# Expert rows go to a row per token and rank by plain scatter instead of being added to totals, and q and k of the second attention move back by a quarter of a group

### What is the reference?

```python
# attention a (causal, linear position bias): x [8, 512, 256], 16 heads of 16
x = x + attention_a(layernorm(x))
x = x + ffn(layernorm(x))
# attention b (scores times a decay, folded latent k and v), same shape
x = x + attention_b(layernorm(x))
x = x + ffn(layernorm(x))

def ffn(x):                                   # T = 4096 tokens, H = 256, I = 128, E = 32
    scores = sigmoid(x @ gate_weight.T)
    sfc = scores + e_score_correction_bias
    # the best 4 of 8 groups of experts by their largest sfc, then the best 6 experts in them
    topk_idx = top_k(masked_by_groups(sfc), 6)
    tw = scores[topk_idx]; tw = tw / (tw.sum(-1) + 1e-20) * 2.5
    for e in range(32):                       # c = weight of the token for expert e, 0 if not chosen
        o = (silu(x @ gate_e.T) * (x @ up_e.T)) @ down_e.T
        routed += c[:, None] * o
    return routed + shared_expert(x)
```

### What was edited?

Each expert row gets a row of its own in `ys`, at six times the token's number plus the rank of the expert among the token's chosen ones, and is written by a plain indirect DMA; the totals and their clearing go. `route` computes the rank by a scan and carries it in 32 more columns per row (`XW` from 292 to 320); VectorE copies the right column to `place` in `experts`, at a column read from a table into a register. Six parts instead of four are then added per token: for the first 512 tokens of attention b by loads and VectorE, for the others by accumulating DMAs, and in `finish` by VectorE in five buffers. In attention b the second half of q moves from quarter 2 to quarter 3 of group 0, and both halves of k from there to quarter 0 of group 1.

```diff
--- before.py
+++ after.py
-XROWS = E * CAP + P
-XW = D + E + 4
-NSUM = 4
-SROWS = B * L + P
+XROWS = E * CAP + 4 * P
+XW = D + 2 * E
+NSPARE = 4
+YROWS = B * L * TOPK + (E + NSPARE) * P
...
-            (0, 2): ([], [], [("q", 1)] if decayed else [("k", 0), ("k", 1)]),
-            (0, 3): ([], [], [("k", 0), ("k", 1)] if decayed else []),
-            (1, 0): ([("onT", 0)], [], []),
+            (0, 2): ([], [], [] if decayed else [("k", 0), ("k", 1)]),
+            (0, 3): ([], [], [("q", 1)] if decayed else []),
+            (1, 0): ([("onT", 0)], [], [("k", 0), ("k", 1)] if decayed else []),
...
+            if owed is not None:
+                for k, part in enumerate(first_parts):
+                    sp.dma_start(part, chosen_rows[:, 0:TB, k, :]).then_inc(first_in, 16)
...
-            def clear(n):
-
-                for total in cleared:
-                    nc.gpsimd.dma_start(total[bass.ds(n * L, L), :].rearrange("(t p) d -> p t d", p=P),
-                                        zrows[:].unsqueeze(1).broadcast_to([P, TB, D])).then_inc(clear_out, 16)
-
-            def collect(q, i):
-
-                wait_alone(pool, owed_in, 16 * (NSUM * q + i))
+            def collect(q, k):
+
+                wait_alone(pool, owed_in, 16 * (TOPK * (q - 1) + k))
                 nc.gpsimd.dma_start(x_res[:, bass.ds(q * TB, TB), :],
-                                    owed[i][bass.ds(q * L, L), :].rearrange("(t p) d -> p t d", p=P),
+                                    chosen_rows[:, bass.ds(q * TB, TB), k, :],
                                     accum_op=ALU.add).then_inc(owed_in, 16)
...
-                    if more and owed and g < 2:
+                    if more and owed is not None and g < 3:
                         collect(n + 2, 2 * g)
                         collect(n + 2, 2 * g + 1)
...
+            if owed is not None:
+                dve.wait_ge(first_in, 16 * TOPK)
+                for k, part in enumerate(first_parts):
+                    wait(dve, first_added, k)
+                    nc.vector.tensor_tensor(x_res[:, 0:TB, :], part, x_res[:, 0:TB, :], ALU.add).then_inc(first_added, 1)
+                dve.wait_ge(first_added, TOPK)
...
-            sp.dma_start(xs_dram[E * CAP:E * CAP + P, :], zrow[:]).then_inc(padded, 16)
+            for i in range(NSPARE):
+                sp.dma_start(xs_dram[E * CAP + i * P:E * CAP + (i + 1) * P, :], zrow[:, 1 + i, :]).then_inc(padded, 16)
...
-                    sp.dma_start(xs_dram[bass.ds(row, P), :], zrow[:]).then_inc(padded, 16)
+                    sp.dma_start(xs_dram[bass.ds(row, P), :], zrow[:, 0, :]).then_inc(padded, 16)
...
+                at(nc.vector.tensor_tensor_scan(rank[:].rearrange("p t e -> p (t e)"),
+                                                keep[:].rearrange("p t e -> p (t e)"),
+                                                mask[:].rearrange("p t e -> p (t e)"), 0.0, ALU.mult, ALU.add))
...
-                nc.vector.tensor_copy(xn[p][:, :, D + E:D + E + 1].bitcast(U32),
-                                      tok[:, bass.ds(n * TB, TB)].unsqueeze(2))
+                nc.vector.tensor_tensor(xn[p][:, :, D + E:XW], rank[:],
+                                        tok[:, bass.ds(n * TB, TB)].unsqueeze(2).broadcast_to([P, TB, E]), ALU.add)
...
-            def add_rows(s_, q, j):
-
+            def send(s_, q, j):
+
+                wait_alone(pool, place_ready, s_ + 1)
                 wait_alone(pool, y_ready, s_ + 1)
-                wait_alone(pool, y_out[(q - NSUM) % NB], summed(q - NSUM, j))
-                token = xt[q % NX][:, D + E:D + E + 1].bitcast(U32)
-                nc.gpsimd.indirect_dma_start(totals[q % NSUM], bass.IndirectOffsetOnAxis(ap=token, axis=0),
-                                             y[q % NB][:], None, compute_op=ALU.add).then_inc(y_out[q % NB], 16)
+                at = place[:, q % NX:q % NX + 1]
+                nc.gpsimd.indirect_dma_start(ys_dram, bass.IndirectOffsetOnAxis(ap=at, axis=0),
+                                             y[q % NB][:], None).then_inc(y_out[q % NB], 16)
...
+                nc.vector.tensor_copy(place[:, q % NX:q % NX + 1],
+                                      xt[q % NX][:, bass.ds(column + E, 1)]).then_inc(place_ready, 1)
...
+                    words(mybir.EngineType.DVE, 2, j, q, True, columns)
                     if not (first and q < 1):
                         turned(s_ - 1, q - 1)
-                    inner(s_, q)
+                    inner(s_, q, columns[q + QUAD])
...
             for q in range(B):
-                for i in range(NSUM):
-                    sp.dma_start(part[q][i][:], rows(totals[i], q)).then_inc(part_in[q], 16)
+                wait(sp, added, q - NR + 1)
+                sp.dma_start(part[q % NR][:], chosen_rows[:, q * TB:(q + 1) * TB]).then_inc(part_in[q % NR], 16)
...
-                x = x_res[:, q * TB:(q + 1) * TB, :]
-                dve.wait_ge(part_in[q], 16 * NSUM)
-                for i in range(NSUM):
-                    wait(dve, added, NSUM * q + i)
-                    nc.vector.tensor_tensor(x, part[q][i][:], x, ALU.add).then_inc(added, 1)
+                x, y = x_res[:, q * TB:(q + 1) * TB, :], part[q % NR]
+                dve.wait_ge(part_in[q % NR], 16 * (q // NR + 1))
+                nc.vector.tensor_tensor(y[:, :, 0:HALF, :], y[:, :, 0:HALF, :], y[:, :, HALF:TOPK, :],
+                                        ALU.add).then_inc(folded, 1)
+                dve.wait_ge(folded, HALF * q + 1)
+                for k in range(1, HALF):
+                    nc.vector.tensor_tensor(y[:, :, 0, :], y[:, :, 0, :], y[:, :, k, :], ALU.add).then_inc(folded, 1)
+                    dve.wait_ge(folded, HALF * q + k + 1)
+                nc.vector.tensor_tensor(x, y[:, :, 0, :], x, ALU.add).then_inc(added, 1)
```

More of the change, by code:

```diff
@@ L92, in attention @@
 def attention(nc, sem, decayed, x_res, ident, identb, maskb, w_dram, tab, qk_dram, m_dram,
-              cleared, owed=None, begin=None):
+              owed=None, begin=None):
     tag = "b" if decayed else "a"
@@ L296, in attention @@
         maxed = m_ready if decayed else p1_max
[L297 to L300, removed]
+        if owed is not None:
+            chosen_rows = owed[0:B * L * TOPK, :].rearrange("(t p k) d -> p t k d", p=P, k=TOPK)
+            spare = sb("spare", [P, TB, D])
+            first_parts = [pt[i][j][:].rearrange("p a (b d) -> p (a b) d", d=D) for i in range(2) for j in range(2)]
+            first_parts += [on[:], spare[:]]
+            first_in = s("first_in")
             owed_in = s("owed_in")
+            first_added = s("first_added")
         if begin:
@@ L457, in place_v @@
                                       ).then_inc(v_ready, 1)
-            def clear(n):
-                for total in cleared:
-                    nc.gpsimd.dma_start(total[bass.ds(n * L, L), :].rearrange("(t p) d -> p t d", p=P),
-                                        zrows[:].unsqueeze(1).broadcast_to([P, TB, D])).then_inc(clear_out, 16)
-            def collect(q, i):
-                wait_alone(pool, owed_in, 16 * (NSUM * q + i))
+            def collect(q, k):
+                wait_alone(pool, owed_in, 16 * (TOPK * (q - 1) + k))
                 nc.gpsimd.dma_start(x_res[:, bass.ds(q * TB, TB), :],
-                                    owed[i][bass.ds(q * L, L), :].rearrange("(t p) d -> p t d", p=P),
+                                    chosen_rows[:, bass.ds(q * TB, TB), k, :],
                                     accum_op=ALU.add).then_inc(owed_in, 16)
-            if owed:
-                for i in range(NSUM):
-                    collect(0, i)
             roots(0)
-            if owed:
-                for i in range(NSUM):
-                    collect(1, i)
+            if owed is not None:
+                for k in range(TOPK):
+                    collect(1, k)
             for g in range(G - 1):
                 place_v(0, g)
[L481 to L484, removed]
             def round_(n, more):
                 for g in range(G):
-                    if more and owed and g < 2:
+                    if more and owed is not None and g < 3:
                         collect(n + 2, 2 * g)
@@ L496, in round_ @@
                     roots(n + 2)
-                clear(n)
             roots(1)
@@ L504, in _ @@
             place_v(B - 1, G - 1)
-            clear(B - 1)
-            pool.wait_ge(clear_out, 16 * NSUM * (B + 1))
         @block.tensor
@@ L808, in variances @@
             def variances(n):
-                if owed:
-                    dve.wait_ge(owed_in, 16 * NSUM * (n + 1))
+                if owed is not None:
+                    wait(dve, owed_in, 16 * TOPK * n)
                 for i in range(TB):
@@ L974 @@
 TP = NSLOT // TQ
+assert TQ == NSPARE
 WE = DC * 2 * FI + D
@@ L1004, in route @@
         xn = [sb(f"rxn{i}", [P, TB, XW]) for i in range(2)]
-        tok = sb("rtok", [P, T + 1])
+        tok = sb("rtok", [P, T])
```

(89 more changed lines are left out.)

### Where does the old version spend its time?

The page is one execution under the profiler, slowest core; times in us unless marked ns, Lnnn a source line. Parts: engine busy times, 40 slices in busy tenths (PEclk is TensorE's granted clock), DMA queues, the critical chain, the costliest instruction groups (busy, mean ns, idle before and its releaser), DMA issues. The chain is left out here.

```text
span 3090.9 us, 55154 instructions
## 1 busy us (share of the span) xinstructions
PE 2448.8 (79%) x13700; PEld 1554.0 (50%) x13701; DVE 1525.5 (49%) x5243; ACT 1175.1 (38%) x2439; POOL 1224.6 (40%) x1044
## 2 busy tenths in 40 slices
PE   4999999956638999943799999999975654999990
PEld 2555555534326777731445554555543433676760
DVE  4566666544523444432566566656624441444445
ACT  2333433410004555540355555555530002555550
POOL 0000000037766888851011011000007775888880
PEclk7899999976769999975799999999987776999995
DMA  6354444363368999977565566555435337999988
GB/s 183 105 131 132 132 127 126 105 224 115 114 159 141 151 151 150 151 119 148 126 139 127 135 167 139 126 132 140 122 99 185 114 133 151 152 151 150 151 138 278
DMA packets 321821, 441.96 MB, mean 143 GB/s; under 512 B 34744, under 2 KB 234312, under 8 KB 321688
## 3 DMA queue, kind: packets, MB, share of 16 engines
q1 hardware_dynamic: 208032, 268.67, 33.8%
q0 software_dynamic: 109440, 167.57, 29.8%
q10 hardware_dynamic: 4224, 4.19, 0.4%
HBM read 223.08 MB, written 217.31 MB: 142 GB/s over the span
## 5 line engine op out<-in xcount | busy, mean ns | idle before, releaser
L1478 POOL DMA_INDIRECT total<-ey,ext x448 | 697.2, 1556 | 195.5 <-issue 116.2
L1506 PE MATMUL ebg<-w_exp,exT 128*128 x1792 | 480.9, 391 | 34.5 <-ACT exT L1548 20.5
L755 ACT ACTIVATE pt_b<-s_b,sfac_b 128x512 f32<-128x512 f32 (+3 forms) x512 | 379.9, 791 | 249.7 <-PE s_b L577 248.6
L867 DVE CUSTOM_DVE_ANT_0 r_b<-r_b,dwin_b 128x512 f32<-128x512 f32 x512 | 344.0, 716 | 227.4 <-PE r_b L554 227.2
L1103 POOL DMA_INDIRECT xs<-rxn,idx x384 | 371.3, 967 | 167.2 <-issue 114.1
L1506 PEld LDWEIGHTS ebg<-w_exp,exT 128*128 128x128 f32 x1792 | 303.5, 190 | 155.2 <-issue 102.3
L1557 ACT ACTIVATE ey<-eby,ext 128x256 f32<-128x256 f32 x448 | 212.7, 475 | 344.8 <-DMA total<-ey,ext 288.1
L867 DVE CUSTOM_DVE_ANT_0 r_a<-r_a,cwin_a 128x128 f32<-128x128 f32 (+3 forms) x512 | 238.6, 517 | 159.8 <-PE r_a L554 136.1
L1593 DVE COPY ehT<-ebh 128x128 f32<-128x128 f32 x448 | 130.8, 292 | 368.4 <-PE ebh L1513 367.6
L574 PE MATMUL s_b<-qst_b,kst_b 104*128 104x128 f32 (+3 forms) x1024 | 280.6, 368 | 35.6 <-ACT pt_b L755 31.8
L1518 PE MATMUL eby<-w_exp,ehT 128*128 x896 | 279.2, 393 | 0.8 <-issue 0.7
(11 more groups left out here) (209 smaller groups left out, 3623.3 us busy)
## 6 DMA issues: line engine op xcount, KB each, us to landing
ext<-xs SPq DMA_DIRECT2D x448, 146.0 KB
qst_b<-qk SPq DMA_DIRECT2D x128, 256.0 KB, 6.3
qst_a<-qk SPq DMA_DIRECT2D x64, 256.0 KB, 4.9
kst_a<-qk SPq DMA_DIRECT2D x64, 256.0 KB, 5.2
total<-zrows_a POOLq DMA_DIRECT2D x32, 512.0 KB, 5.3
w_exp<-in_gu SPq DMA_DIRECT2D x4, 4096.0 KB
x_res<-total POOLq DMA_DIRECT2D x32, 512.0 KB, 9.2
qk<-hi_b SPq DMA_DIRECT2D x64, 256.0 KB
```

The lines of the kernel that those rows point to most:

```text
L755: nc.scalar.activation(pt[d % 2][pair][:, :, q0:q1], sbank[pair][:, :, q0:q1], ACT.Exp, scale=sfac[:, f, kb:kb + 1] if decayed else 1.0).t ...
L867: nc.vector.tensor_tensor_reduce(out=bank[:, 0:cols], in0=bank[:, 0:cols], in1=other, scale=1.0, scalar=LOW, op0=ALU.mult if decayed else ...
L1478: nc.gpsimd.indirect_dma_start(totals[q % NSUM], bass.IndirectOffsetOnAxis(ap=token, axis=0), y[q % NB][:], None, compute_op=ALU.add).then ...
L1506: mm = nc.tensor.matmul(bg[q % 2][:, :], xT[q % 2][:, c, :], w_exp[:, bass.ds(w + c * 2 * FI, 2 * FI)], start=c == 0, stop=c == DC - 1)
```

### How long did it take before?

| | before |
|---|---|
| median of three runs | 3088.96 us (3086.18 to 3090.4) |
| profiled execution, its own time | 3092.47 us |
| span of its profile | 3090.9 us |
| busy PE, DVE, POOL, ACT | 2448.8, 1525.5, 1224.6, 1175.1 us |
| DMA | 441.96 MB, mean 143 GB/s |
| mean granted TensorE clock | 0.88 |

### What happened to the run time?

The edit saved 3.4% of the run time.

The changed kernel takes 2984.07 us (median of four runs, 2978.36 to 2987.1) against 3089.68 us before: ratio 0.9656, 95% interval 0.9638 to 0.9674, 105.6 us less. The prediction was 3067 us. The profiled execution has a span of 2985.4 us against 3090.9 us. Beside the first four experiments the kernel before ran nine times, once in a slow state (3982.84 us at a granted clock of 0.549), and the ratios leave that run out.

The account below looks back on a forecast made before the run. The prediction saw four stretches with different limits, the experts held by the accumulating DMA filling the DMA engines. Terms: -30 + 17 + 10 - 3 - 12 - 4 = -22, so 3067 us, 3035 to 3097 in 8 of 10 cases.

Parts of the forecast that it names:

- The experts' term: Experts: plain scatter instead of the accumulating DMA lets DMA fall below TensorE's pace; 15 us less per ffn, 30 in all.
- the cap: Experts: only TensorE's idle time can be won, at most 18 us in 193 tiles or 21 us per ffn.
- The rounds of attention b: Attention b: later q removes ScalarE's 4.45 us wait per round for stores; 2 us less per round, 12 in all.
- the discount: Rounds of attention b: stacks also come later, nearly when needed, so only 2 us per round of the 4.45 us wait.
- The start of attention b: Before attention b: parallel loads and six adds take some 20 us instead of 25.57, weights queue behind; 3 us less.
- Routing: Routing: rows in `xs` grow by a tenth and the scan lengthens VectorE's chain; 5 us more per ffn, 10 in all.
- the price of the zero rows: End of routing: zero rows, which hold everything there, grow by a tenth; part of the 5 us more per ffn.
- The finish: Finish: moves 29 MB instead of 21, 23 us more at the same rate; longer pieces save some, 17 us more.
- The clearing: Both attentions: the traffic of the cleared totals leaves; 4 us less.
- The feared way to a slower end: VectorE's table reads delay TensorE like the accumulation, later stacks eat attention b's gain, finish pays 23 us: about 3113 us; slower 0.17.

Follow-up runs that it names:

- the first four experiments: In the order told: changed kernel without the q and k move, 3006.24 us; kernel before with the move alone, 3053.62; with plain writes, 3029.63; with wider rows, 3077.90.

### Why was the prediction wrong?

The direction was right, the size was not: 22 us less were forecast, 105.6 us were measured. Two main causes make up most of it. The addition in the experts' indirect DMA cost 53 us over both ffns, because GpSimd needs 1.56 us to issue an adding DMA of 128 rows and 0.96 us for a plain one; with the addition alone taken out of the kernel before, the time fell by 58.8 us and each experts stage from 427 to 401 us. The move of q and k in attention b was worth some 30 us: alone it took 34.8 us off the kernel before, and with it alone undone the changed kernel took 3006.24 us, 22 us more.

**The experts' term (forecast 30 us less, measured 53).** The prediction said that the accumulating DMA fills the DMA engines and that this holds ScalarE. The wait was there, but the holder was GpSimd: it issued every 1.86 us, back to back. The share of 0.96 was that of all queues; the adding one had 0.64 of it. With the added rows cut to half their length the DMA share fell from 0.96 to 0.68 and the kernel's time did not move (ratio 0.9996). The row "ScalarE waits for the DMA" is true of any DMA that is issued late; GpSimd's own rows, 1554 ns each in a narrow range and idle time put down to issue, told who was late.

The step that mis-sized the term was the cap: "at most TensorE's idle time, 21 us per ffn". Each experts stage became 26 to 27 us shorter. TensorE's busy time per tile was no floor: it fell from 1.77 to 1.69 us with the same nine matmuls per tile (309.92 us for 183 tiles after), and to 1.69 us as well when only the addition was removed. So the busy time before held some 0.07 us per tile that went with the wait; the page of the profile says that ends of matmuls are modelled, and whether this is stalling booked as busy or a real slowing is not shown. The Trainium skill warns of the measure in "Perfetto Trace Analysis", section "Identifying the Most-Contended Engine": matmul busy share is not a good measure of how near TensorE is to its peak, because pipelined instructions look smaller in the trace. The traces here agree that the share misleads, though in the other direction: 95% busy was not 95% of the attainable pace.

**The rounds of attention b (forecast 12 us less, measured 33).** The mechanism was right: ScalarE waited 4.45 us in a round for stores that still held a buffer of q, and later q lets them finish. What failed is the discount: "the stacks come later too, nearly when they are needed", which left 2 us per round. The last load for the next stack is issued at 1875.3 us in a round whose group 2 begins at 1885.1 us, and in that round TensorE did not wait for a stack. Instead of 2 us the middle rounds gave 6: of ScalarE's waits in one round, that for the stores fell by 4.0 us and that for the matmuls of k by 2.1 us. Over the second to the sixth round this makes 32 us between the two kernels, 30 us with the move alone and 29 us where it alone was undone; the first round differs by several us between executions of the same code. Whether moving q or moving k did more, no run shows.

Without the move, but with all else changed, the middle rounds were at 102 us again, so the missing clearing was not the reason. What the prediction and the runs left out is the accumulating DMAs that run beside the stores. In the seventh round, which has none of them, the wait was 0.2 us and the round 96.5 us with q and k in their old places, no longer than with the move. So the stores were probably slow because of them, and the move keeps ScalarE from having to wait for slow stores; no run took them out alone.

**The start of attention b (forecast 3 us less, measured 19).** The prediction set 20 us of new work against VectorE's idle time of 25.57 us. That idle time was only what was left after VectorE's own fills: from GpSimd's first record of the stage to the statistics it was 34.4 us before (1365.58 to 1399.94) and 19.0 us after (1326.59 to 1345.61). Four accumulations, each of which waited for the one before, became six loads at once at some 350 GB/s. The experts' last DMA also drained sooner: 3.9 us instead of 7.3 us from its issue to the next stage. With the addition alone taken out of the kernel before, this stretch took 37.1 us instead of 41.6 us, so some 4 us belong to the drain; the other 14 us rest on the traces alone.

**Routing (forecast 10 us more, measured 5 less).** Routing itself became 4.3 us longer over both ffns between the two profiled executions, and 6 us on the mean of all traces, as thought; the scan and the longer rows were not told apart. What failed is the price of the zero rows at its end, by bytes: the two ends came 9.7 us earlier. With rows of 1280 bytes instead of 1168 and nothing else changed, they ran at 328 instead of 213 GB/s and the kernel took 10.5 us less (3 to 13 us by the interval). The kernel before drained slowly in the execution that the table shows: on the mean of four traces each, the wide rows save some 4 us per ffn.

**The finish (forecast 17 us more, measured 11).** The mechanism held. Longer pieces ran at about 420 GB/s instead of 350 to 380, which saved more than was allowed for, and some 3 us came from the sooner drain: with the addition alone taken out the finish took 70.3 us instead of 73.3 us.

**The clearing (forecast 4 us less in both attentions).** This was too little. Attention a fell by 5.9 us between the two profiled executions and by some 10 us on the mean of all (five with the clearing, 631.0 to 637.0 us; three without, 621.3 to 627.4 us). No run took out the clearing alone.

The feared way to a slower end, table reads on VectorE that delay TensorE (its terms add up to 3115 us, not the 3113 us that were written), did not come: with them the experts took the same 401 us as without them.

### What carries over to other kernels?

When one engine waits for a DMA, look at the queue that issues it before blaming the bytes: back-to-back issues of a constant length point to the issuing engine, and halving the bytes tells it in one run. Don't cap a gain by TensorE's idle time, because its busy time can shrink once the stall is gone. A wait of a few microseconds in an in-order engine inside a balanced round can cost its full length or somewhat more, and delaying its producer by a quarter cost nothing here. Look also for a round in which the suspected neighbour is absent: it can test a cause without a new run. And before a stage's difference of a few microseconds is put down to a change, compare several executions of the same code.

### What was not expected of the hardware?

- Issuing an adding indirect DMA of 128 rows took GpSimd 1554 to 1557 ns, with rows of 1024 bytes and of 512 bytes alike; a plain one took 958 ns, and with the longer rows of routing 968 ns. The cost went with the kind, not with the bytes; no run varied the number of rows. The adding kind also made more DMA packets, 143 per DMA with either length of row against 48 for the plain one; that the issue time goes with the packets is not shown.
- At the end of routing, writes of scattered and zero rows to DRAM went at 205 to 240 GB/s with rows of 1168 bytes and at 325 to 334 GB/s with rows of 1280 bytes, over eight drains of each. The Trainium skill, "DMA: Bandwidth & Descriptors", section "How a descriptor splits into AXI transactions", says that a descriptor is cut at boundaries of 256 bytes and that one which does not start on such a boundary costs extra beats, which it tells of reads. In a tensor that starts on such a boundary, rows of 1280 bytes all do and most rows of 1168 do not; the two rates agree with that, here for writes, though no run varied the start of the rows apart from their length.
- Loads in pieces of 6 KB ran at about 420 GB/s in the finish, those in pieces of 1 KB at 350 to 380 GB/s.
